# A two-layer attention and FFN kernel on one core: gate and up with own semaphores, one written order an engine from the end of phase one to the slots, first row maxima on other banks

## The chip, the cores and the metric

One core of a Trainium2 chip. The metric is the time of one execution on the device in microseconds (us); of several executions the median is taken. The kernel is written as one program an engine, with semaphores between them. The engines are TensorE (PE, matmuls; PEld its weight loads), VectorE (DVE), ScalarE (ACT), GpSimd (POOL) and SyncE (SP, which issues DMAs).

## What is computed

The input x has 32 sequences of 64 tokens, 256 wide (2048 tokens), beside a context of the same shape. Four residual layers follow each other:

```python
x = x + xattn0(layernorm(x), ctx)   # keys and values: ctx and new ones; wq, wk, wv, wo are 256x256
x = x + ffn0(layernorm(x))          # 8-bit rounded inputs, ternary weights; width 832
x = x + xattn1(layernorm(x), ctx)   # 8 heads of 8 in 64 channels over 256 positions, rotary
x = x + ffn1(layernorm(x))          # routing to one of 64 tiles of 4 channels, 16-step spline

# ffn0
gate = silu(bitlinear(x, w_gate)); up = bitlinear(x, w_up)
out = bitlinear(gate * up, w_down)   # bitlinear rounds x by its row's maximum to 127 steps
```

The second attention takes, for each row, the maximum of its scores before the exponentials.

## The kernel before

128 tokens are a tile, 16 in all; two tiles are a unit, 8 in all. x stays in SBUF (`xall`).

**Phase one** (layers 1 and 2) is software-pipelined over units. The step `unit(t)` exists on every engine: `a1_*` is the attention of unit t, the second norm and the quantization belong to t-1, and the FFN proper to t-2, in two halves j of one tile each. Units 3 to 6 are a Fori loop; units 7, 8 and 9 are written out behind it, 8 and 9 with an optional argument b. With b they also do the preparation of tile b (0 and 1) of the second attention. One half of the FFN is: `a2_r2` (L959) on TensorE, gate (bf16) into G and up (fp32) into U, 12 matmuls that wait for `xqT_ready`, `h_ready` and `xhT_ready` and raise `gateup_psum` once; `a2_silu` (L627) on ACT, tanh of G (L633), then a scaled copy of U (L635); on VectorE `a2_h` (L1398), h1 from both (L1404), h2 with G (L1407), and `a2_hquant`, six small steps from a row maximum (L1414) to the rounded hq (L1427); `a2_r4` transposes hq, `a2_hT` copies it, `a2_r5` makes the down product (L997), `a2_out` adds it to x (`x2_ready`). th, us, h1 and h2 exist once.

**Preparing a tile t** for the second attention: third norm (`norm_stats` on VectorE; `var_eps`, `rstd`, `shift3` L426 on POOL; `ln3_apply` L661 on ACT), `proj_q`, `proj_k`, `proj_v` on TensorE, `rope_out` (L670) and `cast` (L680) on ACT, `split` on POOL in four steps for q and for k (products with cosine and sine L411 and L412, sum L415, two differences L418 and L421: three bf16 parts of each number), then SP stores the parts in DRAM (L335, six DMAs) and spreads them back by head (L347, four). Rope output and sums lie where phase one had its attention weights (`wattn`). Tile 2 is prepared behind unit 9, after all of x2, and tile 0's eight row maxima (`score_max` L1064, `reduce_max` L1499) are mixed with it. POOL has the tiles one after another.

**The slots** 0 to 15 (`slot` on each engine) are a pipeline over tiles: in slot s the maxima of tile s+1, exponentials of tiles s-1 and s, value products of s-1 (L1107), output of s-2, routing of s-3 and s-4, preparation of s+3 and s+4. Score buffers are three pairs of PSUM banks (`SB`: twin, and the two halves of big, which are G and U in phase one); `score_buf` takes them in turn and `buf_wait` waits for the reader before. `max_turn` (L1077) turns the maxima of tile s, ACT copies them (`max_out` L692), SP writes them as a row. The fifth norm of tile s-3 is applied on VectorE (`ln5_apply`, L1535), between `den_inverse` and `normalize` (L1512); POOL's `scale5`, `shift5`, `signs` follow. Order and engine of each step are written out by hand in each slot function. Behind slot 15 comes a tail of routing and output.

## Time and profile before

| | us |
|---|---|
| median of 3 executions | 562.48 |
| lowest, highest | 561.69, 566.02 |
| the profiled execution | 571.13 |
| its span, first to last instruction | 569.1 |
| loop units 3 to 6, from one down product to the next | 23.5 each |
| slots 5 to 9, from one turn of maxima to the next | 14.8 each |

The profile is of one execution, the one of 571.13 us; 2.0 us of it lie around its span. "Busy" counts the time in which an engine executes; the granted clock is 1.00 at 2.4 GHz and 0.50 at 1.2 GHz, with values between for a stretch that had both. A bracket at the end of a timeline row is the engine's idle time before it and what ended it.

### The profile page before, as it was taken

The page shows a single profiled execution, that of the slowest core. Times are in us where ns is not written, and L with a number is a line of the kernel's source. Part 1 is how long each engine was busy: PE and PEld are TensorE (multiplying, and loading weights), DVE is VectorE, ACT ScalarE, POOL GpSimd, SP SyncE. Part 2 cuts the span into 40 slices and gives each one's busy share as a digit, 9 for nine tenths or more (in the row PEclk, how much of TensorE's full clock was granted, in tenths as well). Part 3 has the DMA queues.
Part 4 walks back from the last instruction along what each step waited for, and adds up shares of the span by engine and source line. Part 5 has one row for each costly group of instructions (what it writes and reads, how often), then busy time and mean ns, then how long its engine had stood idle before and what let it go on. Part 6 is the DMA issues. An engine that isn't in the chain of part 4 may idle for free.

```text
span 569.1 us, 10379 instructions
## 1 busy us (share of the span) xinstructions
PE 440.2 (77%) x3546; PEld 276.5 (49%) x3546; DVE 432.7 (76%) x979; ACT 305.1 (54%) x551; POOL 232.8 (41%) x391
## 2 busy tenths in 40 slices
PE   3797997889898977474489988889999889788130
PEld 2576675668676654342245544444444444335020
DVE  4557778776877776442678999999999998934876
ACT  1212432453444442442289888888888885664214
POOL 3000000000000011415556888888888873456410
PEclk9766978997999997875679999999999997878555
DMA  8931010101011000204324434444344431000004
GB/s 282 310 108 36 2 38 2 37 0 37 0 37 35 3 28 1 74 37 122 110 68 126 121 123 120 122 123 122 122 124 122 122 113 57 2 2 1 1 0 147
DMA packets 48219, 43.16 MB, mean 76 GB/s; under 512 B 4334, under 2 KB 44462, under 8 KB 48046
## 3 DMA queue, kind: packets, MB, share of 16 engines
q1 hardware_dynamic: 39213, 36.29, 20.8%
q10 hardware_dynamic: 8960, 6.29, 3.9%
q8 instruction: 25, 0.41, 0.3%
q14 instruction: 21, 0.16, 0.1%
HBM read 27.73 MB, written 14.68 MB: 75 GB/s over the span
## 4 chain that ended last, share of the span: by engine, by line
PE 46%; DVE 26%; issue 13%; ACT 9%; POOL 3%; DMA 1%; POOLq 1%; DVEq 0%; SPq 0%; ACTq 0%
DVE lookf L1499 11%; PE bank L1107 10%; PE big L968 8%; PE twin L935 3%; PE twin L924 3%; PE twin L876 3%; PE bank L1138 2%; PE twin L883 2%; PE big L1090 2%; PE bank L893 2%; PE big L1064 2%; DVE kT L1524 1%; ACT outf L633 1%; ACT outf L635 1%; ACT hqT L640 1%
## 5 line engine op out<-in xcount | busy, mean ns | idle before, releaser
L394 POOL TENSOR_TENSOR rs<-ve,halfneg 128x1 f32<-128x1 f32 (+1 forms) x64 | 38.5, 601 | 195.2 <-DVE ve L1318 193.1
L1499 DVE TENSOR_REDUCE lookf<-big 128x4 bf16<-128x1024 f32 x85 | 101.4, 1208 | 12.5 <-PE big L1064 12.0
L711 ACT ACTIVATE PB<-big 128x1024 f32<-128x1024 f32 x86 | 87.0, 1023 | 18.0 <-PE big L1090 17.5
L1107 PE MATMUL bank<-PB,VZ 128*32 128x256 f32 x1024 | 73.1, 408 | 1.0 <-ACT ob L704 1.0
L1499 DVE TENSOR_REDUCE lookf<-twin 128x4 bf16<-128x1024 f32 x43 | 51.9, 1208 | 10.3 <-PE twin L1064 9.9
L968 PE MATMUL big<-PB,xhT 128*128 128x416 f32 x128 | 51.2, 546 | 0.0
L711 ACT ACTIVATE PB<-twin 128x1024 f32<-128x1024 f32 x42 | 43.0, 1023 | 8.3 <-PE twin L1090 8.2
L633 ACT ACTIVATE outf<-big,aGh 128x832 f32<-128x832 f32 x16 | 15.3, 954 | 55.8 <-PE big L968 51.0
L1107 PEld LDWEIGHTS bank<-PB,VZ 128*32 128x32 f32 x1024 | 28.3, 114 | 30.8 <-issue 19.2
L1090 PE MATMUL big<-QS,KS 49*128 49x256 bf16 x344 | 34.4, 280 | 8.4 <-DVE lookf L1499 8.3
L411 POOL TENSOR_TENSOR wattn<-wattn,cos 128x256 f32<-128x256 f32 x32 | 23.7, 740 | 34.1 <-ACT wattn L670 34.1
L1064 PE MATMUL big<-KS,QS 48*128 48x256 bf16 x340 | 33.8, 285 | 3.5 <-DVE lookf L1499 2.0
L968 PEld LDWEIGHTS big<-PB,xhT 128*128 128x128 f32 x128 | 26.4, 208 | 19.0 <-issue 18.0
L680 ACT CAST parts<-wattn 128x256 bf16<-128x256 f32 x64 | 26.0, 407 | 17.1 <-POOL wattn L415 11.2
L1404 DVE SCALAR_TENSOR_TENSOR outf<-outf 128x832 f32<-128x832 f32 x16 | 16.4, 1025 | 21.4 <-ACT outf L635 15.5
L670 ACT ACTIVATE wattn<-bank,bias 128x256 f32<-128x256 f32 x60 | 25.5, 482 | 10.4 <-PE bank L1028 5.9
L1028 PE MATMUL bank<-xn,wqb 128*128 128x256 f32 x60 | 19.7, 457 | 12.2 <-ACT xn L661 12.2
L418 POOL TENSOR_TENSOR wattn<-wattn,parts 128x256 f32<-128x256 f32 x32 | 21.6, 674 | 17.5 <-ACT parts L680 16.7
L421 POOL TENSOR_TENSOR parts<-wattn,parts 128x256 bf16<-128x256 f32 x32 | 21.5, 673 | 15.9 <-ACT parts L680 15.9
L968 PE MATMUL big<-wgT,xqT 128*128 128x416 bf16 x64 | 15.9, 377 | 13.1 <-DVE outf L1407 13.1
L1090 PEld LDWEIGHTS big<-QS,KS 49*128 49x128 bf16 x344 | 13.6, 97 | 22.6 <-DVE lookf L1499 13.3
L415 POOL TENSOR_TENSOR wattn<-wattn 128x256 f32<-128x256 f32 x32 | 23.3, 730 | 1.6
(214 smaller groups left out, 1030.6 us busy)
## 6 DMA issues: line engine op xcount, KB each, us to landing
scr<-parts SPq DMA_DIRECT2D x32, 192.0 KB, 2.1
QS<-scr SPq DMA_DIRECT2D x32, 192.0 KB
KS<-scr SPq DMA_DIRECT2D x32, 192.0 KB
scr<-parts SPq DMA_DIRECT2D x32, 128.0 KB, 2.1
kT<-in_ctxT ACTq DMA_DIRECT2D x16, 128.0 KB, 2.4
vb<-in_ctx ACTq DMA_DIRECT2D x16, 128.0 KB, 2.7
PB<-in_slopes_row SPq DMA_DIRECT2D x1, 2048.0 KB, 9.0
cst<-in_ctx ACTq DMA_DIRECT2D x16, 128.0 KB, 4.0
```

The lines of the kernel that those rows point to most:

```text
L394: nc.gpsimd.tensor_tensor(rs, ve, halfneg[:, 0:w], ALU.pow).then_inc(sem[name + "_rstd"], 1)
L411: nc.gpsimd.tensor_tensor(rope[:, a, 0, :], rope[:, a, 0, :], cos[:, :], ALU.mult)
L415: nc.gpsimd.tensor_tensor(qk[:, a, :], rope[:, a, 0, :], rope[:, a, 1, :], ALU.add).then_inc(sem["qk_sum"], 1)
L418: nc.gpsimd.tensor_tensor(qkr[:, a, :], qk[:, a, :], parts[:, a, 0, :], ALU.subtract).then_inc(sem["rest1"], 1)
L670: last = nc.scalar.activation(rope[:, a, i, :], proj_bank(t)[:, i * D:(i + 1) * D], ACT.Identity, bias=bias[:, 2 * a + i:2 * a + i + 1])
L680: nc.scalar.copy(parts[:, a, i, :], (qkr if i else qk)[:, a, :]).then_inc(sem["part2" if i else "part1"], 1)
L711: nc.scalar.activation(PB[:, k, :], buf.rearrange("p s n -> p (s n)"), ACT.Exp, scale=float(HC) ** -0.5).then_inc(sem["exp_ready"], 1)
L968: last = mm(dst[:, f, :], src[:, c, j * P:(j + 1) * P], w[:, c, f * FH:(f + 1) * FH], start=c == 0, stop=c == DC - 1)
L1064: last = mm(buf[:, par, i * D:(i + 1) * D], QS[u][r:r + 48, b, pair, tt * P:(tt + 1) * P], KS[u][r:r + 48, b, pair, :], start=True, stop=True)
L1090: last = mm(buf[:, par, st * D:(st + 1) * D], KS[u][r:r + 49, b, pair, st * P:(st + 1) * P], QS[u][r:r + 49, b, pair, :], start=True, stop ...
L1107: last = mm(AV[32 * g:32 * g + 32, half * D:(half + 1) * D], VZ[u][:, st * 4 + g, at:at + 32], PB[:, 4 * half + g, par * 512 + st * D:par ...
L1499: V.tensor_reduce(col, buf.rearrange("p a (i n) -> p a i n", i=2), AX, ALU.max).then_inc(sem["max_ready"], 1)
```

## The change

1. In phase one `gateup_psum` is replaced by `up_psum` and `gate_psum`. TensorE does up first, when ACT has copied the last one, then gate, when h2 is done. ACT copies up first, then tanh. This holds in the loop too. In code, quantization and norm helpers are cut into single steps, `a1_s2` and `a1_qkv` into q, k and v.
2. Behind the loop, units 7 to 9, the preparation of tiles 0 to 2, and the eight maxima of tile 0 become one flat list of calls on each of VectorE, TensorE, ACT and POOL, mixed. TensorE's wait for all of `x2_ready` ahead of them is gone.
3. Tile 0's maxima use buffers 0, 0, 0, 0, 2, 1, 0, 2 (`HEAD`) with own waits, where it was the rotation; the down product of unit 7 goes to bankD both times (`down_bank`); `proj_q` and `proj_k` of tile 2 go to bankC.
4. In the slots the orders of all four engines are rewritten, and `ln5_apply` of tiles 0 to 12 moves to ACT, with a shift of its own on POOL; tiles 13 to 15 stay on VectorE.

The diff, cut to its core:

```diff
@@ TensorE
-            def a2_r2(t, j):
-                pe.wait_ge(sem["xqT_ready"], t + 1)
...
-                pe.wait_ge(sem["xhT_ready"], t + 1)
-                for w, src, dst in ((wgT, xqT, G), (wuT, xhT, U)):
...
+            def a2_up(t, j):
+                pe.wait_ge(sem["xhT_ready"], t + 1)
+                pe.wait_ge(sem["w_ready"], 3)
+                if not (isinstance(t, int) and t == 0 and j == 0):
+                    pe.wait_ge(sem["up_ready"], t * 2 + j)
...
+                last.then_inc(sem["up_psum"], 1)
+            def a2_gate(t, j):
+                pe.wait_ge(sem["xqT_ready"], t + 1)
+                pe.wait_ge(sem["w_ready"], 3)
+                if not (isinstance(t, int) and t == 0 and j == 0):
+                    pe.wait_ge(sem["h_ready"], t * 2 + j)
...
+                last.then_inc(sem["gate_psum"], 1)
@@ TensorE, score_max
-                buf_wait(here, m, 1)
-                buf = score_buf(here, m, 1)
+                if t > 0:
+                    buf_wait(here, m, 1)
+                elif m == 0:
+                    pe.wait_ge(sem["vz_ready"], 1)
+                    pe.wait_ge(sem["x2_ready"], NT - 3)
+                elif m in (4, 5):
+                    pe.wait_ge(sem["up_ready" if m == 4 else "h_ready"], NT)
+                else:
+                    pe.wait_ge(sem["max_ready"], m if m < 4 else m - 2)
+                buf = score_buf(here, m, 1) if t > 0 else SB[HEAD[m]]
@@ TensorE, behind the loop
-            unit(UNITS - 1)
-            unit(UNITS, 0)
-            unit(UNITS + 1, 1)
-            pe.wait_ge(sem["x2_ready"], NT)
-            proj_q(2)
-            for m in range(MAXG):
-                score_max(*tile(0, 0), m, -1)
-                if m == 2:
-                    proj_k(*tile(0, 2))
-            proj_q(3)
+            a1_s1(7); a2_up(5, 0); a2_gate(5, 0); a1_k(7); a1_v(7); a1_q(7); a2_gate(5, 1)
+            a2_r4(5, 0); a1_s3(7); a2_up(5, 1); a1_s4(7); a2_r5(5, 0); a1_s5(7); a2_r1h(6)
+            a2_r1(6); a1_s6(7); a2_up(6, 0); proj_q(0); a2_gate(6, 0); a2_r4(5, 1); a2_up(6, 1)
+            proj_k(0); a2_gate(6, 1); a2_r1h(7); a2_r5(5, 1); proj_v(0); a2_r4(6, 0); proj_q(1)
+            a2_up(7, 0); a2_r1(7); proj_k(1); a2_gate(7, 0); a2_r5(6, 0); a2_r4(6, 1); a2_up(7, 1)
+            proj_v(1); a2_gate(7, 1); score_max(0); proj_q(2); a2_r5(6, 1); score_max(1)
+            proj_k(2); a2_r4(7, 0); score_max(2); a2_r5(7, 0); score_max(3); score_max(4)
+            a2_r4(7, 1); a2_r5(7, 1); score_max(5); score_max(6); score_max(7); proj_q(3)
@@ ACT, behind the loop
-            unit(UNITS - 1)
...
-            unit(UNITS, 0)
-            unit(UNITS + 1, 1)
...
+            load_ctx(2); a1_head(7); a2_up(5, 0); a2_gate(5, 0); a1_v(7); a1_k(7); a1_q(7)
+            a2_hT(5, 0); a2_gate(5, 1); ln3_apply(0); a1_exp(7); a1_pT(7); a2_up(5, 1)
+            load_ctx(1); load_ctx(0); a1_oT(7); a2_xhT(6); a2_xqT(6); a2_up(6, 0); a2_gate(6, 0)
+            rope_out(0, 0); a2_hT(5, 1); cast(0, 0, 0); rope_out(0, 1); a2_up(6, 1); cast(0, 0, 1)
+            a2_gate(6, 1); ln3_apply(1); a2_xhT(7); cast(0, 1, 0); cast(0, 1, 1); v_out(0)
+            rope_out(1, 0); a2_hT(6, 0); a2_xqT(7); cast(1, 0, 0); a2_up(7, 0); a2_gate(7, 0)
+            rope_out(1, 1); a2_hT(6, 1); ln3_apply(2); cast(1, 1, 0); cast(1, 0, 1); a2_up(7, 1)
+            cast(1, 1, 1); v_out(1); a2_gate(7, 1); rope_out(2, 0); rope_out(2, 1); a2_hT(7, 0)
+            cast(2, 0, 0); cast(2, 1, 0); cast(2, 0, 1); cast(2, 1, 1); ln3_apply(3); load_ctx(3)
+            a2_hT(7, 1)
@@ VectorE, behind the loop: begins and ends
+            pair_bn("ln2", 6); h_up(5, 0); norm_bn("ln3", 0); h_gate(5, 0); hq_max(5, 0)
+            pair_aggr("ln2", 6); hq_clip(5, 0); hq_inverse(5, 0); hq_scale(5, 0); pair_var("ln2", 6)
+            norm_aggr("ln3", 0); hq_add(5, 0); hq_int(5, 0); quant_norm(6); quant_max(6); a1_max(7)
...
+            reduce_max(0, 0); h_up(7, 1); a2_out(6, 1); h_gate(7, 1); reduce_max(0, 1)
+            hq_max(7, 1); hq_clip(7, 1); reduce_max(0, 2); hq_inverse(7, 1); hq_scale(7, 1)
+            hq_add(7, 1); a2_out(7, 0); hq_int(7, 1); reduce_max(0, 3); reduce_max(0, 4)
+            a2_out(7, 1); reduce_max(0, 5); reduce_max(0, 6); reduce_max(0, 7)
@@ ACT, slot: new order
+                rope_out(s + 3, 0); max_out(s); ln5_apply(s - 3); soft(0); soft(1)
+                o_out(s - 2); rope_out(s + 3, 1); soft(2); cast(s + 3, 0, 0); soft(3)
+                load_ctx(s + 4); cast(s + 3, 1, 0); soft(4); soft(5); cast(s + 3, 0, 1)
+                route_sign(s - 3); soft(6); ln3_apply(s + 4); v_out(s + 2); cast(s + 3, 1, 1)
+                av_out(s - 1); soft(7)
@@ POOL, slot: new order
+                split(s+3, 0, 0); scale5; route_mask; split(s+3, 0, 1); var_eps("ln3"); split(s+3, 1, 0)
+                shift5; split(s+3, 1, 1); signs; split(s+3, 0, 2); add4; var_eps("ln4"); rstd("ln3")
+                rstd("ln4"); shift3; split(s+3, 1, 2); split(s+3, 0, 3); split(s+3, 1, 3)
+                var_eps("ln5"); rstd("ln5"); shift("ln5")
@@ VectorE, slot: new order
+                norm_bn("ln3"); route_key; den_inverse; route_best; normalize; route_onehot
+                maxima(0); norm_aggr("ln3"); maxima(1); maxima(2); residual; maxima(3)
+                norm_bn("ln4"); maxima(4); norm_aggr("ln4"); route_slice; maxima(5); route_tiles
+                ln4_apply; route_sums; ln5_bn; maxima(6); norm_aggr("ln5"); maxima(7); route_cluster
@@ TensorE, slot: new order
+                av_turn; max_turn; maxima(0); scores(0); scores(1); proj_k; o_turn; maxima(1)
+                scores(2); maxima(2); weighted(0, 2); out_proj; scores(3); maxima(3); weighted(2, 2)
+                maxima(4); scores(4); scores(5); weighted(4, 2); maxima(5); scores(6)
+                weighted(6, 2); proj_v; maxima(6); maxima(7); scores(7); proj_q
```

In this cut, calls stand several on a line, unit numbers stand for UNITS - 1 (7) to UNITS - 3 (5), and arguments that follow from the tile are left out.

## Rows read from the trace of the kernel before

**Rows 1.** Busy time in stretches (x instructions), from unit 7 to five steady slots.

```profile
core 0: us, PE busy (x) PEld busy (x) DVE busy (x) ACT busy (x) POOL busy (x), PEclk, DMA share, GB/s
184.00:207.00 23.00, 20.96 (x133) 15.72 (x131) 16.46 (x46) 10.92 (x20) 0.69 (x1) 1.00 0.08 25
207.00:257.50 50.50, 32.58 (x146) 20.03 (x143) 27.08 (x68) 18.96 (x32) 14.09 (x22) 0.80 0.10 33
257.50:281.00 23.50, 8.77 (x48) 4.58 (x48) 10.56 (x15) 5.36 (x13) 12.79 (x22) 0.65 0.39 116
184.00:281.00 97.00, 62.31 (x324) 40.34 (x321) 54.10 (x127) 35.24 (x65) 27.57 (x44) 0.81 0.17 51
338.20:411.80 73.60, 66.61 (x750) 35.01 (x750) 72.83 (x144) 62.27 (x110) 63.70 (x111) 1.00 0.40 118
```

**Rows 2.** Waits of 207 to 281.8: total us, times, longest.

```profile
POOL wattn L411 <- ACT wattn L670: 30.0, 4, 13.0
...
ACT outf L633 <- PE big L968: 19.8, 3, 8.3
...
PE bank L1028 <- ACT xn L661: 12.2, 2, 7.4
```

**Rows 3.** Timeline: start, duration, what; one half of the FFN, and up at full clock.

```profile
207.69 2.96 PE L968 MATMUL big<-PB,xhT 128*128 128x416 f32 x8
...
238.23 1.03 DVE L1404 SCALAR_TENSOR_TENSOR outf<-outf 128x832 f32<-128x832 f32 x1 [5.84 <-ACT outf L633]
...
240.57 1.55 PE L968 MATMUL big<-wgT,xqT 128*128 128x416 bf16 x4 [5.84 <-DVE outf L1407]
...
241.91 4.16 PE L968 MATMUL big<-PB,xhT 128*128 128x416 f32 x8
...
242.67 0.59 DVE L1427 TENSOR_SCALAR hq<-outf 128x832 bf16<-128x832 f32 x1
...
246.16 0.95 ACT L633 ACTIVATE outf<-big,aGh 128x832 f32<-128x832 f32 x1 [6.13 <-PE big L968]
...
248.05 1.02 DVE L1404 SCALAR_TENSOR_TENSOR outf<-outf 128x832 f32<-128x832 f32 x1 [4.79 <-ACT outf L635]
```

**Rows 4.** Timeline: unit 7's transposes, and unit 6's second-norm statistics.

```profile
183.52 0.60 PE L867 MATMUL twin<-ident,xn 128*128 128x128 f32 x4
...
184.46 0.74 DVE L1309 BATCH_NORM_STATS2 st<-xall 128x6 f32<-128x256 f32 x2
```

**Rows 5.** Single lines (min/median/max ns); L1535 in the slots (busy us, mean ns).

```profile
L1360 DVE TENSOR_SCALAR xn<-xall,mv,rs x16: 406/411/415, 37.0 to 210.1; 128x256 f32<-128x256 f32 x8, 128x256 f32 x8
...
L1535 DVE TENSOR_SCALAR kT<-kT,mv,rs 128x256 f32<-128x256 f32 x5 | 3.4, 680 | 0.0
...
L661 ACT ACTIVATE xn<-xall,nb,rs x16: 590/600/602, 212.5 to 448.1; 128x256 f32<-128x256 f32 x16
...
L426 POOL TENSOR_SCALAR nb<-mv,rs x16: 267/267/1130, 210.8 to 445.2; 128x1 f32<-128x1 f32 x16
...
L411 POOL TENSOR_TENSOR wattn<-wattn,cos x32: 721/730/896, 224.1 to 458.7; 128x256 f32<-128x256 f32 x32
```

**Rows 6.** Timeline: first turn of maxima, slot 0, and those of slots 5 and 9.

```profile
281.83 0.37 PE L1077 MATMUL bank<-identb,lookf 128*16 128x128 bf16 x2 [0.48 <-ACT wattn L670]
...
349.46 0.27 PE L1077 MATMUL bank<-identb,lookf 128*16 128x128 bf16 x2
...
408.62 0.27 PE L1077 MATMUL bank<-identb,lookf 128*16 128x128 bf16 x2
```

**Rows 7.** Timeline: tile 0's last part on POOL, its spread's last issue on SP.

```profile
236.51 0.67 POOL L421 TENSOR_TENSOR parts<-wattn,parts 128x256 bf16<-128x256 f32 x1 [0.51 <-ACT parts L680]
...
240.23 1.33 SPq L347 DMA_DIRECT2D KS<-scr  x2
```

**Rows 8.** Chain that ended last, in a steady slot.

```profile
351.95 0.07 DVE kT L1535
352.02 0.46 issue
```

606 lines of the change are left out of this document (453 added, 153 removed).

## Prediction

> **What bounds the kernel now.** I read the views in this order: busy time in stretches, the waits, the timeline, the chain that ended last.
>
> The stretches [rows 1] show three regimes. In the last loop-like unit (184 to 207) TensorE works 21.0 of 23 us at a full clock, and in the loop it is the bound. From 207 to 281 the FFN drains for two more units, and then tiles 2 and 0 are prepared for the slots; there TensorE works 32.6 of 50.5 and 8.8 of 23.5 us at a granted clock of 0.80 and 0.65, VectorE 27.1 and 10.6: nobody is the bound, latency is. In five steady slots (338.2 to 411.8) VectorE works 72.8 of 73.6 us: it is the bound there, with TensorE at 66.6, POOL at 63.7, ACT at 62.3.
>
> The waits of 207 to 281.8 [rows 2] say what the latency is: engines wait for each other in turn (POOL 30.0 us for ACT's rope output, ACT 19.8 us for gate and up, TensorE 12.2 us for the third norm's output). One half of the FFN [rows 3]: h2 is done at 240.3 and only then may TensorE start gate and up, 12 matmuls in one group; they last until about 246, ACT then runs tanh (0.95) and behind it the copy, VectorE starts the next half at 248.05. That is 7.7 us, of which VectorE has 2.9 us of work (up to hq at 243.26) and then 4.8 us of nothing.
>
> **The change part by part.**
>
> *Gate and up apart.* Up waits only for ACT's copy of the last up, gate for h2. After h2 there remain 4 bf16 matmuls (1.55 us at half clock [rows 3], 0.7 to 0.9 at full, being a quarter of 12's group) and tanh 0.95: 1.7 to 2.6 us instead of 7.7, and VectorE's own 2.9 us of quantization covers them. Up (2.96 us at full clock, 4.16 partly at half [rows 3]) and its copy move beside VectorE. In the Fori loop I count this as nothing: scores and the softmax's maximum stand behind the same matmuls on TensorE, which is busy 21 of 23 us [rows 1], and ACT's copy ran beside nothing that waited. Bounds 0 to -0.9 us a unit for four units (one ACT operation); I take 0, since TensorE's work is unchanged.
>
> *The lists.* From unit 7 on each engine has one order; it is all work that stands in 184 to 281 today. VectorE's sum there is 54.1 us [rows 1], eight maxima of tile 0 and the four norms of tiles 0 to 3 included. So it can't end before 184.0+54.1=238.1. TensorE's 62.3 us, partly at half clock, is some 55 at full clock: close to as long. To the 54.1 I add VectorE's idle time, found by walking the lists by hand with the durations of this trace, from the transposes at 183.5 [rows 4]:
> - h of unit 5 now stands second, behind the statistics that end at 185.2 [rows 4]. TensorE starts up at 184.1, up 2.8, gate 0.7, ACT's tanh ends at 188.8: 3.6 us idle, work that today fills it (quantization of unit 6) is late instead.
> - the second h of unit 5 waits for up, now behind the scores, and its copy behind the transposed probabilities: 1.0 us.
> - the first h of unit 7 waits for a tanh that ACT runs after an hT copy, a cast and the xqT copy: 2.0 us.
> - five short waits (score maximum, softmax sums, y, last down product, last tanh): 1.6 us.
>
> Sum 54.1+8.2=62.3, which gives 246.3. Three things are added. (1) Half clock: today's stretches had it [rows 1]; the new lists keep TensorE busy over 80% until about 232 and nearer 60% behind, so I add 2 us (bounds 0 and 8, the latter all of the last 20 us at half clock). (2) POOL's rope splits now run beside VectorE's quantization. A VectorE operation of the same shape takes 0.411 us where POOL is idle and 0.680 in the slots where it works, and POOL's 0.27 us shift took 1.13 when the two-input h operation of 238.23 ran [rows 3, 5]. 17 VectorE operations on two inputs or in SBUF alone lie beside POOL's splits: 17 times 0.27, some 0.8 of them hit: 4 us (bounds 0 and 12, by a whole 0.73 us of a POOL product each [rows 5]). (3) Hand-overs that a walk rounds away: 2 us (bounds 0 and 14, see the rivals). Lead-in ends at 254.3 against 281.8 [rows 6]: **27.5 us gained**.
>
> The Trainium skill (SBUF — State Buffer, Who interferes with whom) says that VectorE with two SBUF inputs, or in a two-port mode, and GpSimd lock each other out whole, whichever comes second. The pair 1.13 against 0.27 agrees. It speaks against this change, which puts both engines side by side; by the rule alone, without the average above, the term of 4 us would be up to 12, and the result 8 us later.
>
> What could be late in place of these: the DMAs of the parts. Tile 0's last difference now ends at about 221.5. Today it ended at 237.18 and the spread was issued by 241.56 [rows 7], 4.4 us; with some 2.5 us to land it is there at 228, before the two x2 (230.6) for which the first maximum waits. SP's queue keeps its order, store and spread of tiles 1 and 2 (parts at about 233 and 242) pass before the max rows of tile 0: tile 2's land by 249. The context loads move on ACT, 0.35 us each, into gaps. First maxima use the bank pair that the down product leaves, one after another (four on it, then one each on up and gate, one on the pair again): each waits for its forerunner's reduction, hidden by the FFN's steps that VectorE has between them; only the last down product shows, counted above.
>
> *Slots.* VectorE's fifth-norm application leaves it for tiles 0 to 12. In the chain it stands with 0.07 and 0.46 us [rows 8]; VectorE's 0.53 us go. On ACT it costs the 0.60 us of the equal operation less 0.09 overlap, on POOL a shift of 0.27 [rows 5], both unshown at that place. For a slot of 14.79 us ((408.62-349.46)/4 [rows 6]) loads become VectorE 14.1, TensorE 13.3, POOL 13.0, ACT 13.0 and its DMA issue 0.33. All below 14.3, so VectorE stays the bound. The new wait: ACT's exponentials queue behind the application, which waits for POOL's shift. VectorE ends the statistics before its last maximum, POOL needs 0.22+0.57+0.27, so the shift is there when the maximum's row is out; cost 0. The order inside the slot moves the first maximum behind 2.1 us of short operations; TensorE has the value rows' turn, the transposes and next tile's projection there. I take 0.45 of 0.53 us, for the 11 slots in which VectorE is full: **5.0 us** (bounds: +6.9 for 13 slots in full; below, the rivals). Slots 0 to 2, one at half clock, I count equal. The tail behind the last slot is untouched.
>
> **Sum.** 27.5+5.0=32.5. On the profiled execution, 571.1 us (span 569.1), this gives 538.6. It is 8.6 us above the median of 562.5; part of its half clock in 207 to 281 may be missing from the others, and can't be saved there. I take 1.5 us for that: 562.5-32.5+1.5= **531.5 us**.
>
> **The rivals.**
> - *The slots don't gain* (536.5 us): VectorE waits for the ring in which ACT applies the fifth norm, POOL scales, masks, adds, and only then makes the fourth norm's rstd. Counted from one last maximum to the next: 1.4 (ACT) + 9.1 (POOL, behind the rope's second output) + 3.7 (VectorE) = 14.2, equal to the new bound; a few tenths more and slots stay at 14.8. For: the closeness. Against: the walk meets VectorE on time. 0.15.
> - *The lists wait for each other* (545 us): an in-order list holds everything behind a late item, and my walk assumes each duration. If every engine's small delays add up, half of the 27.5 is lost: +13.8. For: ACT's list mixes waits for POOL (casts) with those for TensorE. Against: in the drain VectorE is 87% full by the walk, and others have room. 0.18.
> - *Slower* (575 us): in the slots POOL's ln5 operations stand behind three splits that wait for ACT's casts, and ACT's next exponentials behind the application that waits for POOL. Today POOL's wait for such a cast is 1.0 us a slot; if all three come late each time, 3 us a slot for 13 slots is 39 us: 562.5-27.5+1.5+39. It decides from 2.0 us a slot on (26 over 13). Against: both engines have 1.1 us to spare. 0.03.
> - *The lists don't overlap what they should* (557 us): waits on buffers (rope over the weights, h over th and us) keep today's order, only the split semaphore counts: 3 halves by 2. 0.04.
>
> **How the numbers follow.** Forecast 0.60, with its own range of 523 to 538 (clock 0 to 8, lock 0 to 8, slots 0.3 to 0.53). The range that holds 8 in 10: 519, if lock and clock cost nothing and slots give all, to 547, which takes in most of the second rival. About 1% (5.6 us) is what a measurement tells from no change. Faster by more: the first three cases, 0.93, and a share of the last, 0.94; same 0.03; slower 0.03.
>
> **What would show it.** Right: TensorE's first turn of the maxima (two matmuls) at 252 to 257 instead of 281.8; VectorE busy over 80% of 184 to 254; next h at most 3.5 us behind h2; tanh behind 4 matmuls; slots of 14.3 to 14.5 us. Wrong: VectorE idle in pieces of over 3 us behind 190, or POOL operations over 1 us in number (lock too small); exponentials on ACT waiting for the application, or the fourth norm's on VectorE waiting for POOL (rival one); a half clock over all of 230 to 270. A wait of the first score maximum on its spread would refute the DMA step.

## The result and the profile after

| | before | after |
|---|---|---|
| median of 4 executions, us | 564.25 (561.69 to 570.52) | 534.05 (533.37 to 534.20) |
| the profiled execution | 571.13 | 534.06 |
| its span | 569.1 | 532.3 |

The ratio is 0.9446, 95% interval 0.9401 to 0.9491. The forecast was 531.5 (519 to 547), so the time is 2.5 us above it. The experiments below ran in three sets, each beside its own runs of the kernel before (566.32, 566.57 and 567.44 us median), so they are compared by their ratios and by the stretches of their profiles.

Between landmarks of the timeline the 36.8 us between the two spans divide like this (us; a turn is the start of TensorE's two matmuls of the row maxima, as in [rows 6]):

| stretch | before | after | difference |
|---|---|---|---|
| start to unit 7's transposes | 183.52 | 178.58 | -4.9 |
| from there to the first turn (the lead-in) | 98.31 | 66.68 | -31.6 |
| slots 0 to 2 | 38.99 | 42.34 | +3.4 |
| slots 3 and 4 | 28.64 | 28.05 | -0.6 |
| slots 5 to 11 | 103.53 | 101.38 | -2.1 |
| slots 12 to 14 | 45.54 | 45.37 | -0.2 |
| the rest | 70.57 | 69.90 | -0.7 |

The first row can't be put down to the change. The loop's period is 23.47 in both (its first two steps take 27.88 and 26.10 before, 30.20 and 23.47 after, nearly the same together), and 4.6 of the 4.9 us lie ahead of it: unit 3's transposes start at 82.60 before and at 77.97 after, but `act_ln5` and `warm` below, which have the new loop too, have them at 82.45 and 82.51. Kernels with the new loop reach unit 7's transposes between 177.9 and 183.0, the two profiled ones with the old loop at 183.5 and 183.9; a small gain of the loop isn't ruled out by that, and none is shown.

The stretches of the kernel after, which answer to [rows 1]: unit 7 with TensorE as the bound, the drain, its end, the whole lead-in, seven steady slots. The columns are those of [rows 1].

```profile
184.00:207.00 23.00, 22.08 (x127) 15.78 (x127) 20.21 (x65) 11.68 (x22) 5.72 (x9) 1.00 0.04 12
207.00:231.00 24.00, 20.11 (x122) 13.24 (x120) 22.13 (x43) 15.98 (x32) 19.22 (x27) 1.00 0.35 100
231.00:245.26 14.26, 8.37 (x53) 5.01 (x54) 12.18 (x18) 5.09 (x10) 6.20 (x10) 0.69 0.54 162
178.58:245.26 66.68, 55.98 (x325) 37.70 (x324) 56.15 (x129) 35.13 (x66) 31.14 (x44) 0.93 0.28 81
315.65:417.00 101.35, 88.77 (x1050) 50.28 (x1050) 100.86 (x198) 90.15 (x161) 91.13 (x163) 1.00 0.40 119
```

In 207 to 231 VectorE works 22.1 of 24 us, where it had 27.1 of 50.5. The largest piece of the lead-in's gain lies behind the last addition to x, on which unit 7's last down product ends. In the kernel before it is

```profile
257.34 0.48 DVE L1433 SCALAR_TENSOR_TENSOR xall<-bank,bD,xall 128x256 f32<-128x256 f32 x1 [3.87 <-PE bank L997]
```

and the first turn follows 24.0 us behind its end, since tile 2's preparation and all of tile 0's maxima come only then. After, the last addition (at 240.94, below) ends 3.8 us ahead of the turn. Over the lead-in its busy time is about what it was (55.02 us in 183.52 to 281.83, now 56.15), and its idle time fell from 43.3 to 10.5 us. The long waits of [rows 2] are gone.

The timeline of the kernel after, one half of the FFN as in [rows 3] and VectorE's idle times over 1 us (in brackets, with what ended them):

```profile
182.92 0.95 ACT L691 ACTIVATE outf<-big,aGh 128x832 f32<-128x832 f32 x1
183.90 1.03 DVE L1611 SCALAR_TENSOR_TENSOR outf<-outf 128x832 f32<-128x832 f32 x1 [3.79 <-ACT outf L691]
...
195.57 1.02 DVE L1611 SCALAR_TENSOR_TENSOR outf<-outf 128x832 f32<-128x832 f32 x1 [1.22 <-issue]
...
215.00 1.02 DVE L1617 TENSOR_TENSOR outf<-big,outf 128x832 f32<-128x832 f32 x1
...
219.45 0.87 PE L1085 MATMUL big<-wgT,xqT 128*128 128x416 bf16 x4
...
220.37 0.95 ACT L691 ACTIVATE outf<-big,aGh 128x832 f32<-128x832 f32 x1
221.35 1.03 DVE L1611 SCALAR_TENSOR_TENSOR outf<-outf 128x832 f32<-128x832 f32 x1 [1.25 <-ACT outf L691]
...
238.95 1.89 PE L1116 MATMUL bank<-wdT,hqT 104*128 104x256 bf16 x8 [1.10 <-ACT hqT L696]
...
240.94 0.48 DVE L1671 SCALAR_TENSOR_TENSOR xall<-bank,bD,xall 128x256 f32<-128x256 f32 x1 [1.99 <-PE bank L1116]
```

Gate is 4 matmuls of 0.87 us together, tanh starts 0.05 us behind it and the next h 0.03 us behind tanh. That holds for the durations. The next h still starts 5.3 us behind the end of h2 here (216.02 to 221.35; 5.3 to 9.4 over the five pairs), but VectorE works in most of it. The holes named in the prediction (3.6, 1.0, 2.0 us and five small ones) are seen at 183.90, 195.57 and 221.35 with 3.79, 1.22 and 1.25 us. The last down product costs 1.99 instead of some 0.3.

The price of VectorE and POOL side by side, VectorE's quantization in the lead-in of the kernel after (mean ns behind the comma):

```profile
L1650 DVE TENSOR_SCALAR outf<-outf,hm 128x832 f32<-128x832 f32 x6 | 4.9, 812 | 0.1
L1657 DVE TENSOR_SCALAR hq<-outf 128x832 bf16<-128x832 f32 x6 | 4.3, 719 | 0.1
L1588 DVE TENSOR_SCALAR xh<-xn,ainv 128x256 f32<-128x256 f32 x4 | 1.8, 538 | 0.0
...
L1572 DVE TENSOR_SCALAR xn<-xn,ascale 128x256 f32<-128x256 f32 x4 | 1.7, 454 | 0.0
L1560 DVE TENSOR_SCALAR ascale<-arec 128x2 f32<-128x2 f32 x2 | 0.9, 434 | 0.0
```

The same operations had 653, 594, 433, 346 and 169 ns before. With two more (222 to 413 ns, and the two-input h, 1025 to 1061) they sum to 3.7 us more. That is a sum of record lengths, and records of neighbours overlap: VectorE's busy time, which counts an overlap once, grew by only 1.1 us (55.02 to 56.15), with one maximum less (some 1.2 us) and one statistics more (some 0.4) among it, so by some 1.9 for equal work. POOL's first product of the rope went from 773 to 974 ns.

### The profile page after: what moved, and what is told of

It reads as the page before. It is cut to its first block, busy times and chain, and to the rows that moved or that the text cites. A ratio compares the mean times of both kernels' runs of the same rounds, so it can differ in the third digit from the quotient of the medians.

```text
span 532.3 us, 10448 instructions
## 1 busy us (share of the span) xinstructions
PE 423.1 (79%) x3546; PEld 270.7 (51%) x3546; DVE 430.3 (81%) x966; ACT 310.5 (58%) x564; POOL 238.7 (45%) x404
## 3 DMA queue, kind: packets, MB, share of 16 engines
HBM read 27.73 MB, written 14.68 MB: 80 GB/s over the span
## 4 chain that ended last, share of the span: by engine, by line
PE 39%; DVE 31%; issue 15%; ACT 10%; POOL 3%; DMA 1%; POOLq 1%; DVEq 0%; SPq 0%; ACTq 0%
DVE lookf L1741 12%; PE bank L1236 5%; PE big L1074 4%; ACT PB L774 3%; PE big L1193 3%; PE twin L1032 2%; PE twin L1043 2%; PE twin L977 2%; PE big L1219 2%; PE bank L1267 2%; PE twin L988 2%; PE bank L1001 2%; POOL rs L406 1%; DVE st L1718 1%; PE bank L1158 1%
## 5 line engine op out<-in xcount | busy, mean ns | idle before, releaser
L1741 DVE TENSOR_REDUCE lookf<-big 128x4 bf16<-128x1024 f32 x83 | 99.9, 1211 | 10.3 <-PE big L1193 9.6
L1741 DVE TENSOR_REDUCE lookf<-twin 128x4 bf16<-128x1024 f32 x45 | 54.5, 1211 | 3.7 <-PE twin L1193 3.3
L1074 PE MATMUL big<-PB,xhT 128*128 128x416 f32 x128 | 47.5, 514 | 0.0
L423 POOL TENSOR_TENSOR wattn<-wattn,cos 128x256 f32<-128x256 f32 x32 | 24.8, 774 | 24.0 <-ACT wattn L726 23.9
L396 POOL TENSOR_SCALAR ve<-mv 128x1 f32<-128x1 f32 x48 | 11.3, 235 | 46.3 <-DVE mv L1730 44.4
L1074 PEld LDWEIGHTS big<-PB,xhT 128*128 128x128 f32 x128 | 23.6, 190 | 15.8 <-issue 15.5
L433 POOL TENSOR_TENSOR parts<-wattn,parts 128x256 bf16<-128x256 f32 x32 | 22.9, 715 | 8.1 <-ACT parts L736 8.0
L424 POOL TENSOR_TENSOR wattn<-wattn,sin 128x256 f32<-128x256 f32 x32 | 23.2, 726 | 0.0
L1219 PEld LDWEIGHTS big<-QS,KS 49*128 49x128 bf16 x344 | 15.2, 98 | 14.8 <-issue 6.7
L430 POOL TENSOR_TENSOR wattn<-wattn,parts 128x256 f32<-128x256 f32 x32 | 22.1, 691 | 1.4 <-ACT parts L736 1.4
```

Of the source, the lines that this page charges most:

```text
L423: nc.gpsimd.tensor_tensor(rope[:, a, 0, :], rope[:, a, 0, :], cos[:, :], ALU.mult)
L424: nc.gpsimd.tensor_tensor(rope[:, a, 1, :], rope[:, a, 1, :], sin[:, :], ALU.mult).then_inc(sem["rope_mul"], 1)
L1074: last = mm(U[:, f, :], xhT[:, c, j * P:(j + 1) * P], wuT[:, c, f * FH:(f + 1) * FH], start=c == 0, stop=c == DC - 1)
L1219: last = mm(buf[:, par, st * D:(st + 1) * D], KS[u][r:r + 49, b, pair, st * P:(st + 1) * P], QS[u][r:r + 49, b, pair, :], start=True, stop ...
L1741: V.tensor_reduce(col, buf.rearrange("p a (i n) -> p a i n", i=2), AX, ALU.max).then_inc(sem["max_ready"], 1)
```

## The experiments

### Gate and up alone, and the lists without them

`sem_only`: the kernel before with part 1 of the change (a2_up and a2_gate in the place of a2_r2 and a2_silu, in the loop and behind it), all else as before.

```diff
-                    a2_r2(t - 2, 0)
+                    a2_up(t - 2, 0)
+                    a2_gate(t - 2, 0)
```

> The kernel before, with gate and up on own semaphores (up first on TensorE and on ACT) and nothing else. Theory: the loop's period stays at 23.5 us, since TensorE is its bound; in units 8 and 9 the h of a half no longer stands behind 12 matmuls, so three to four of VectorE's waits of 4 to 6 us lose 2 to 3 us each: the first turn of maxima comes 6 to 10 us earlier, ratio to before 0.982 to 0.990. Rival A, the semaphores give nothing without the lists, since ACT, TensorE and POOL stand in turn anyway: ratio 0.997 to 1.003. Rival B, part of the change's gain lies in the loop: a period under 23.3 us.

Measured: 556.92 us, ratio 0.9813 [0.9746, 0.9880], whose interval lies on both sides of 2%. Lead-in 91.48 us (before 98.31), loop period 23.47 as before. The turn comes earlier by the forecast 6 to 10 us and rival B (a gain in the loop) isn't seen. The ratio stands for some 10 us and the lead-in for 6.8 of them; the rest isn't behind the first turn (287.44 us in all, before 287.27), and the stretch ahead of the lead-in varies by that much.

`joined`: the kernel after, but up also waits for h2 again.

```diff
@@ a2_up, TensorE
                     pe.wait_ge(sem["up_ready"], t * 2 + j)
+                    pe.wait_ge(sem["h_ready"], t * 2 + j)
```

> The changed kernel, but up also waits for h2 as gate does; the lists stay. Theory: in the lists up's 8 matmuls (2.8 us) again stand between h2 and tanh for the halves of units 6 and 7, where VectorE has 2.9 us of work of its own to cover them: 1 to 2.5 us for each of four halves, 4 to 9 us later than the changed kernel, ratio to before 0.952 to 0.961. Rival A, the lists hide it wholly: as the changed kernel, 0.943 to 0.948. Rival B, the own semaphores are the larger part of the gain: 0.97 or more.

Measured: 542.64 us, 0.957 [0.9495, 0.9645], as the theory had it. Lead-in 74.14 us. The lead-in of `sem_only` by busy time (columns of [rows 1]):

```profile
177.88:269.36 91.48, 61.05 (x329) 39.37 (x328) 56.28 (x129) 36.31 (x66) 28.55 (x45) 0.85 0.19 57
```

The three groups of VectorE with most idle time in the lead-in of `joined` (idle us and what ended it behind the last bar):

```profile
L1612 DVE SCALAR_TENSOR_TENSOR outf<-outf 128x832 f32<-128x832 f32 x6 | 6.2, 1040 | 8.1 <-ACT outf L691 6.8 <-issue 1.2
L1742 DVE TENSOR_REDUCE lookf<-twin 128x4 bf16<-128x1024 f32 x5 | 6.1, 1215 | 2.5 <-PE twin L1194 2.5
L1672 DVE SCALAR_TENSOR_TENSOR xall<-bank,bD,xall 128x256 f32<-128x256 f32 (+1 forms) x5 | 2.4, 479 | 5.1 <-PE bank L1117 5.1
```

The semaphores are worth 6.8 us with the old order and 7.5 with the new; the lists are worth 24.2 without the semaphores (98.31 to 74.14). The two parts add (6.8 + 24.2 = 31.0 of 31.6). In `joined` VectorE waits 1.9 us more for tanh (8.1 against 6.2), 3.1 more for the down product (5.1 against 2.0) and 2.5 for the first tile's scores, where it had no such wait in the kernel after: 7.5 together. The late gate and up hold everything behind them on TensorE's list.

Of the 24.2 us, 20.2 lie behind the last addition to x: from its end to the first turn it is 24.0 us before, 23.9 in `sem_only`, and 3.8 in `joined` and in the kernel after. Whether the mixing needed every engine's list, or how much TensorE's dropped wait for all of x would have given alone, wasn't run.

### The slots

`old_slots`: the lists of the slots on all four engines as before, with the fifth norm on VectorE; the new lead-in stays. `ln5_vector`: the new slots, but `ln5_apply` back on VectorE.

```diff
@@ ln5_vector, VectorE's slot
                     route_best(s - 4)
+                if route:
+                    ln5_apply(s - 3)
@@ ACT's slot
-                if 0 <= s - 3 and s < NT:
-                    ln5_apply(s - 3)
```

> The changed kernel with the slots of the kernel before on all four engines, and the fifth norm's application on VectorE throughout. Theory: the new slots gain 0.3 us in each of the slots from the fourth on (3 to 4 us), and lose 3 us in slots 0 to 2, where the clock is at half and maxima wait behind more work of TensorE: the two cancel, ratio 0.942 to 0.950, slots 5 to 12 at 14.8 us, slots 0 to 2 together 39 to 40 us. Rival A: slots 0 to 2 are slow only because the half clock lasts a slot longer, in either order; then they stay at 42 us, and the ratio is 0.950 to 0.954. Rival B, the forecast's: the new slots give 5 us, ratio 0.954 or more.

> The changed kernel with its new slot orders, but the fifth norm's application of tiles 0 to 12 on VectorE, ahead of the output's normalization. Theory: VectorE is full in the slots; it gets 0.68 us of work back, and route_key, which runs 0.59 us in the changed kernel and 0.32 before, goes back only in part, since it still stands beside POOL's products: slots of 14.8 to 15.0 us where they are 14.45, 4 to 6 us later, ratio 0.952 to 0.957. Rival A (the lock is a sum that moves from one VectorE operation to another): slots of 14.6 to 14.75, 1.5 to 3.5 us later, 0.947 to 0.952. Rival B, the ring over ACT costs what the move saves: within 1 us of the changed kernel.

A steady slot is the mean of slots 5 to 11 here and below; in the kernel after it is 14.48 (slot 5 14.68, the others 14.45).

Measured: `old_slots` 532.36 us, 0.9399 [0.9329, 0.9469], steady slot 14.78, slots 0 to 2 38.57; `ln5_vector` 536.41 us, 0.9485 [0.9411, 0.9559], steady slot 14.72, slots 0 to 2 42.36. Of `old_slots`, both rivals fell (slots 0 to 2 don't stay at 42, and the new slots don't give 5 us). Of `ln5_vector`, rival A came: slots of 14.6 to 14.75, where the theory had 14.8 to 15.0.

So the new slots as a whole give nothing: `old_slots` isn't slower than the kernel after. From the first turn to slot 12 its profile has 170.7 us against 171.8. Behind slot 11 it has 3.9 us less too (111.4 against 115.3), with lists that need 116.1 in the kernel before; its granted clock was 1.00 in slot 14, against 0.78 in the kernel after, so those 3.9 us are not put down to the order. With the old order ahead of them, the 0.30 us a steady slot divide into 0.06 by the order and 0.24 by the move; the next two runs show that the other way round they divide otherwise. The new order costs 3.8 us in slots 0 to 2 of these profiles, whose clocks differ (see below).

`mixed`: the old lists in slots 0 to 2 (with ln5's move), the new ones from slot 3. `act_ln5`: the old lists in all slots, with ln5's move alone.

```diff
@@ act_ln5, against the kernel before's slots: ACT
                     max_out(s)
+                if 0 <= s - 3 and s < NT:
+                    ln5_apply(s - 3)
@@ VectorE
-                if route:
-                    ln5_apply(s - 3)
@@ POOL, end of the slot
+                if 0 <= s - 2 < NT - 3:
+                    shift("ln5", 1, mv5, s - 2)
```

> The changed kernel, with slots 0 to 2 in the order of the kernel before and slots 3 to 15 in the new one. Theory: the new order loses in the first three slots because it puts the turn of the maxima, which waits for ACT to read the last projection, ahead of the maxima, and at half clock that projection takes 2.1 us; with the old order there slots 0 to 2 take 38.5 to 39.5 us instead of 42.3, and the later slots stay at 14.45: 3 to 4 us faster than the changed kernel, ratio to before 0.934 to 0.941. Rival: what is gained there is only put off, since slots 3 and 4 (14.0 and 14.05, under the 14.45 of the rest) caught up with it; then under 1.5 us of it remain.

> The changed kernel with the slots' four old lists, except that the fifth norm's apply stays on ScalarE (behind the maximum's drain) and its shift on POOL (last). Theory A (the new order of the slots is worth nothing of its own; the 0.33 us a slot are ln5's move): a steady slot of 14.45 to 14.5 us, the first three slots 38.2 to 38.6, all 16 starts apart from the last ones as in the mixed kernel, ratio to before 0.935 to 0.941. Theory B (the old order can't use the time that VectorE gets back, TensorE or ScalarE is late instead): a steady slot of 14.7 to 14.8, ratio 0.940 or above.

Measured: `mixed` 533.44 us, 0.9421 [0.9374, 0.9468], slots 0 to 2 38.18, steady slot 14.49; `act_ln5` 532.32 us, 0.9358 [0.9326, 0.9391], slots 0 to 2 38.71, steady slot 14.28. In `mixed` slots 0 to 2 came as forecast (4.2 us less than in the kernel after, and slots 3 and 4 didn't eat it), but the time didn't: the ratio is 0.25% lower, inside both intervals, where 3 to 4 us were expected. For `act_ln5` theory A named 14.45 to 14.5: neither theory held for the steady slot, since with the norm on ACT the new order costs 0.20 us a slot. With the norm on VectorE it had given 0.06. Seen from the other side, the move gives 0.50 us in the old order (14.78 to 14.28) and 0.24 in the new one (14.72 to 14.48). `act_ln5` is the best of the simple versions: one edit less than the change and 0.9% below it (by the two ratios; their intervals just part).

`rotation` below, of the same set and with the new slots, has 534.77 us and 0.9438.

What the order costs there is read in VectorE's groups over seven steady slots. The kernel after (315.65 to 417.00; mean ns behind the comma):

```profile
L1808 DVE TENSOR_SCALAR vb<-key,kmax 128x64 f32<-128x64 f32 x7 | 4.9, 699 | 0.0
L1799 DVE SCALAR_TENSOR_TENSOR key<-tsc,key 128x64 f32<-128x64 f32 x8 | 4.7, 587 | 0.0
...
L1766 DVE TENSOR_SCALAR kT<-xall,mv,rs 128x256 f32<-128x256 f32 x7 | 4.2, 601 | 0.0
```

The same three operations in `act_ln5` (320.49 to 420.45):

```profile
L1761 DVE TENSOR_SCALAR kT<-xall,mv,rs 128x256 f32<-128x256 f32 x7 | 5.3, 752 | 0.5
...
L1803 DVE TENSOR_SCALAR vb<-key,kmax 128x64 f32<-128x64 f32 x7 | 3.6, 521 | 0.0
...
L1794 DVE SCALAR_TENSOR_TENSOR key<-tsc,key 128x64 f32<-128x64 f32 x7 | 1.5, 208 | 0.0
```

`light_after` and `light_before`: the kernels after and before, in which POOL's five rope operations of tile 3 and later work on 8 of their 256 columns; that part of the result is left out, the order and the semaphores stay.

```diff
+                w = D if t < 3 else 8
...
-nc.gpsimd.tensor_tensor(qk[:, a, :], rope[:, a, 0, :], rope[:, a, 1, :], ALU.add)
+nc.gpsimd.tensor_tensor(qk[:, a, 0:w], rope[:, a, 0, 0:w], rope[:, a, 1, 0:w], ALU.add)
```

> The changed kernel; from tile 3 on POOL's rope products, sums and differences work on 8 of 256 columns, so queries and keys of those tiles are not computed in the others. Theory (VectorE and POOL lock each other): POOL is idle most of a slot, VectorE's route_key, route_onehot and ln4_apply fall from 0.59, 0.70 and 0.60 us to about 0.2, 0.25 and 0.41, and the steady slot from 14.45 to 13.4 to 13.8 us. Rival: the durations are the operations' own, they and the slot stay within 0.1 us.

> The same cut of POOL's work in the kernel before. Theory: ln5_apply 0.68 to about 0.41 us, ln4_apply 0.71 to 0.41, route_onehot 0.63 to 0.25, and the slot from 14.79 to 13.8 to 14.1 us; the distance to light_after, 0.35 to 0.45 us a slot, is then the bare price of the fifth norm's application on VectorE. Rival (the lock is a sum that passes from one operation to the next): without it both kernels differ by the full 0.53 us of the forecast or more.

Measured, one execution each, so their times say nothing: `light_after` 532.07 us, steady slot 14.01; `light_before` 568.03 us, steady slot 14.17 (before 14.79). The rows of key, onehot and ln4 fell as the theory had it and refute the rival by which their lengths are their own. Three forecasts missed: the slot of `light_after` (13.4 to 13.8), the fifth norm's application in `light_before` (0.69 us instead of 0.41), and the distance between the two slots (0.16 instead of 0.35 to 0.45). VectorE's three operations in `light_after`, over its seven steady slots:

```profile
L1767 DVE TENSOR_SCALAR kT<-xall,mv,rs 128x256 f32<-128x256 f32 x7 | 3.0, 422 | 0.0
L1809 DVE TENSOR_SCALAR vb<-key,kmax 128x64 f32<-128x64 f32 x7 | 1.7, 246 | 0.0
L1800 DVE SCALAR_TENSOR_TENSOR key<-tsc,key 128x64 f32<-128x64 f32 x8 | 1.7, 210 | 0.0
```

The fifth norm's application in `light_before`, and what POOL does beside it, a product of the routing that this cut leaves whole:

```profile
380.22 0.64 POOL L433 TENSOR_TENSOR wk<-kT,vb 128x256 f32<-128x256 f32 x1 [1.10 <-DVE vb L1567]
...
380.32 0.69 DVE L1536 TENSOR_SCALAR kT<-kT,mv,rs 128x256 f32<-128x256 f32 x1
```

So its 0.69 us are no proof that it is long by itself, and `light_before` doesn't give its bare price. Set side by side (mean ns a slot, then us a slot):

| | key | onehot | ln4 | ln5 | sum | VectorE idle | steady slot |
|---|---|---|---|---|---|---|---|
| before | 321 | 626 | 709 | 680 | 2336 | 0.15 | 14.79 |
| `old_slots` | 318 | 622 | 706 | 681 | 2327 | 0.16 | 14.78 |
| `ln5_vector` | 551 | 604 | 582 | 487 | 2224 | 0.07 | 14.72 |
| after | 587 | 699 | 601 | on ACT | 1887 | 0.07 | 14.48 |
| `act_ln5` | 208 | 521 | 752 | on ACT | 1481 | 0.23 | 14.28 |
| `light_before` | 216 | 239 | 405 | 691 | 1551 | 0.22 | 14.17 |
| `light_after` | 210 | 246 | 422 | on ACT | 878 | 0.57 | 14.01 |

So 1.0 of the 1.9 us that these three take in the kernel after is waiting for POOL. The move takes 0.68 us off VectorE, and the new order gives 0.23 of them back: it puts route_key, which had hardly waited, beside a rope product. In the new order the application itself had been shorter (487 against 681 ns), so moving it saved less. Among the three kernels with the norm on ACT the slot follows the sum plus VectorE's idle time: from after to `light_after` 1.01 less work and 0.50 more idle time make 0.51 (measured 0.47), from after to `act_ln5` 0.41 and 0.16 make 0.25 (measured 0.20). Against the kernels with the norm on VectorE the sum overstates: from before to after it falls by 0.45, VectorE's busy time by only 0.23 (14.64 to 14.41 a slot), since records overlap and others grew. In `light_after` VectorE is no longer the whole bound: of its 0.57 us of idle time, 0.41 wait for TensorE's maxima. Without its idle time the slot would be 13.4 us, as forecast.

The Trainium skill (SBUF — State Buffer, Who interferes with whom) says that operations of VectorE with two SBUF inputs, or in a two-port mode, lock with POOL, that reductions don't, and that the order of issue decides who waits. The kinds agree: the maxima (PSUM to SBUF reductions) take 1206 ns beside the full POOL and 1215 beside the light one, while the two-input key takes 587 against 210. That either engine can be the one that waits agrees with the lead-in, where rows of both grew; which of two overlapping operations was issued first wasn't read. That the neighbours decide is what the rows of `act_ln5` show: the same operations with the old lists on all four engines, 0.4 us less.

### Slots 0 to 2 and the clock

`warm`: the kernel after, with matmuls of 512 columns whose results are overwritten, put where TensorE waits for h, the projections or the maxima at the end of the lead-in (21 of them), and three ahead of each of slot 0's maxima.

```diff
@@ TensorE, behind the loop
+            pe.wait_ge(sem["h_ready"], NT)
+            warm(big[:, 0, :], 6)
             a2_r4(UNITS - 1, 1)
```

> The changed kernel with 21 more matmuls (128 x 512, results unused, into banks that are free) where TensorE waits between the maxima of tile 0 and unit 7's last products, and 3 more ahead of each of the maxima of slot 0. Theory: the granted clock falls at 236.8 because TensorE is half idle from 230 on, and stays at half for 27 us; kept busy it stays at full, the last down product and slots 0 and 1 lose their half-clock length: the first turn 1 to 2 us earlier, slots 0 to 2 at 38 to 40 us instead of 42.3, in all 3 to 5 us faster. Rival A: the clock falls nevertheless, and the added matmuls at half clock (0.43 us each) cost 2 to 8 us. Rival B: the clock stays, but slots 0 to 2 are bound by the order of the work and not by TensorE: under 1 us gained.

Measured: 534.14 us, 0.941 [0.9346, 0.9474], which can't be told from the kernel after, where 3 to 5 us were expected. Its profile does have 3.8 us less: lead-in 65.07 us, slots 0 to 2 40.15. Two stretches of `warm`, at the end of the lead-in and in slot 0, with a granted clock of 1.00 (the first of the last three numbers):

```profile
231.00:245.00 14.00, 12.40 (x93) 7.25 (x95) 13.19 (x20) 6.64 (x13) 10.11 (x14) 1.00 0.62 179
245.00:259.60 14.60, 12.88 (x88) 5.51 (x89) 11.68 (x14) 6.95 (x14) 7.51 (x13) 1.00 0.24 78
```

Slots 0 to 2 of the kernel after in the same view, clock 0.78:

```profile
245.26:287.60 42.34, 38.07 (x359) 20.59 (x359) 31.90 (x44) 32.40 (x56) 25.48 (x45) 0.78 0.33 99
```

The half clock at the end of the lead-in costs 1.6 us (66.68 against 65.07).

`rotation` puts the first tile's eight maxima back in the old rotation of banks.

```diff
-        HEAD = (0, 0, 0, 0, 2, 1, 0, 2)
+        HEAD = (0, 2, 1, 0, 2, 1, 0, 2)
```

> The changed kernel with the first tile's eight maxima back in the old rotation of banks (0,2,1,0,2,1,0,2) and their waits to match. Theory A (my forecast: the first banks are worth nothing, since the last down product and VectorE's reduces end the lead-in): lead-in within 0.5 us of 66.7 and the time within 1 us of the changed kernel's. Theory B (the four maxima on bank 0 let scores start while unit 7's gate and up still hold the others): lead-in 1.5 to 3 us longer.

Measured: 534.77 us, 0.9438 [0.9400, 0.9476], lead-in 66.42 us. The first banks are worth nothing, as theory A has it. Its slots 0 to 2 took 39.60; its profiled execution had the full clock back sooner. By granted clock in the 14 us behind the first turn (two halves of 7 us):

| | lists of slots 0 to 2 | clock | slots 0 to 2 |
|---|---|---|---|
| before, `sem_only` | old | 0.74, 0.52 | 38.99, 38.97 |
| `old_slots`, `act_ln5` | old | 0.50, 0.67 | 38.57, 38.71 |
| `mixed` | old | 0.88, 0.63 | 38.18 |
| `rotation` | new | 0.89, 0.63 | 39.60 |
| `joined` | new | 0.70, 0.55 | 42.10 |
| after, `ln5_vector` | new | 0.50, 0.50 | 42.34, 42.36 |

At a like clock the new order costs 1.4 us in these slots where the clock starts nearly full (`rotation` against `mixed`), and 3.1 where it is lower (`joined` against before). The 3.6 to 3.8 us between the kernel after and `old_slots` or `act_ln5` are at unlike clocks: theirs was back sooner (0.67 against 0.50 in the second half), and whether the old order brought it back is open. `warm` stays at 40.15 with a full clock, its own matmuls in slot 0 included. In these profiles the old lists' slots hardly go with the clock (38.2 to 39.0), the new ones' do (39.6 to 42.4). The rows show how the new order makes the maxima wait behind TensorE's projection and ACT's reading of it. In the kernel after:

```profile
242.16 2.08 PE L1149 MATMUL bank<-xn,wqb 128*128 128x256 f32 x4
...
244.27 0.84 ACT L726 ACTIVATE wattn<-bank,bias 128x256 f32<-128x256 f32 x2 [5.38 <-PE bank L1149]
...
245.26 0.37 PE L1206 MATMUL bank<-identb,lookf 128*16 128x128 bf16 x2 [1.02 <-ACT wattn L726]
245.56 0.61 PE L1193 MATMUL big<-KS,QS 48*128 48x256 bf16 x4
...
246.21 1.22 DVE L1741 TENSOR_REDUCE lookf<-big 128x4 bf16<-128x1024 f32 x1 [0.97 <-PE big L1193]
```

The projection takes 2.08 us at half clock; ACT's rope output stands ahead of the maximum's drain, TensorE's turn waits 1.02 us for it, and the maxima, now behind the turn, reach VectorE 0.97 us late. Over slots 0 to 2 this wait is 8.2 us on one buffer, against 4.8 in `mixed`. That group of VectorE in the kernel after:

```profile
L1741 DVE TENSOR_REDUCE lookf<-big 128x4 bf16<-128x1024 f32 x16 | 19.1, 1217 | 8.2 <-PE big L1193 8.2
```

And in `mixed`, over its slots 0 to 2:

```profile
L1877 DVE TENSOR_REDUCE lookf<-big 128x4 bf16<-128x1024 f32 x16 | 19.3, 1219 | 4.9 <-PE big L1274 4.8
```

### The hole at h(5,0), and everything together

`quant_first`: VectorE quantizes unit 6 ahead of h(5,0), into the 3.8 us hole.

```diff
             pair_bn("ln2", UNITS - 2)
-            h_up(UNITS - 3, 0)
+            pair_aggr("ln2", UNITS - 2)
+            pair_var("ln2", UNITS - 2)
             norm_bn("ln3", 0)
+            quant_norm(UNITS - 2)
+            quant_max(UNITS - 2)
+            h_up(UNITS - 3, 0)
             h_gate(UNITS - 3, 0)
```

> The changed kernel with VectorE's statistics and quantization of unit 6 ahead of unit 5's h(5,0) (and unit 6's rstd ahead of var_eps of tile 0 on POOL), into the 3.8 us in which VectorE waits for the tanh. Theory A (VectorE's list bounds the lead-in, and a hole in it costs its length): the hole goes, the lead-in is 63 to 64 us instead of 66.7, the ratio to before 0.937 to 0.942. Theory B (the chain of unit 5's h and down product is as late as VectorE's list): the hole comes back later, at the transposed h, the statistics of unit 7 or the last down product; lead-in 66 to 67, time as the changed kernel's.

Measured: 533.62 us, 0.9393 [0.9358, 0.9429]; lead-in 66.40 us. The lead-in is theory B's. The ratio would fit theory A's range, but its interval meets that of the kernel after, so the lead-in decides: theory A fell. In its timeline VectorE's idle times over 0.9 us are:

```profile
184.01 1.02 DVE L1611 SCALAR_TENSOR_TENSOR outf<-outf 128x832 f32<-128x832 f32 x1 [0.99 <-ACT outf L691]
...
190.85 0.42 DVE L1509 TENSOR_REDUCE nmax<-bank 128x2 f32<-128x256 f32 x1 [1.82 <-PE bank L1014]
...
195.39 1.03 DVE L1611 SCALAR_TENSOR_TENSOR outf<-outf 128x832 f32<-128x832 f32 x1 [1.38 <-issue]
...
221.19 1.02 DVE L1611 SCALAR_TENSOR_TENSOR outf<-outf 128x832 f32<-128x832 f32 x1 [1.25 <-ACT outf L691]
...
240.78 0.48 DVE L1671 SCALAR_TENSOR_TENSOR xall<-bank,bD,xall 128x256 f32<-128x256 f32 x1 [1.99 <-PE bank L1116]
```

The hole shrinks by 2.8 us and comes back as 1.8 at unit 7's score maximum, in small pieces beside it. h(5,0) itself starts where it did, counted from the transposes (5.32 us against 5.32 behind them). In 184 to 207 TensorE works 22.08 of 23 us: it is the bound there, and VectorE's list only from about 207 on.

`best_mix`: `quant_first`, `mixed` and the lead-in's part of `warm` together.

> Together: unit 6's quantization first, the old lists for slots 0 to 2, the new ones from slot 3, and products into free banks that keep TensorE busy while it waits late in the lead-in. If the terms add up (quantization first 3 us, full clock in the lead-in 1.6, old lists in slots 0 to 2 some 3.5): 8 us below the changed kernel, 525 to 527 us, ratio to before 0.925 to 0.932. If the holes only move: 529 to 532, ratio 0.936 to 0.940.

Measured: 530.49 us, 0.9336 [0.9306, 0.9366]. Lead-in 64.73, slots 0 to 2 39.43, steady slot 14.48. The sum of terms named (525 to 527) isn't reached: the quantization gives 0.3 instead of 3, the clock its 1.6, and the slots 2.9, with the clock at 0.98 and 0.50 in the first two stretches of 7 us. The time is that of the other forecast (529 to 532). It can't be told apart from `act_ln5` (0.9358). The old lists in all slots with the matmuls of `warm` weren't tried.

## Why the prediction was right, and where not

**What bounds the kernel.** Right for the drain before (latency, nobody the bound) and for the steady slots. For the new lead-in I summed VectorE's list throughout; TensorE's "close to as long" 55 us (55.98 measured) is what decides in its first third. The sum is right because the holes that I took over from the walk are where VectorE waits for TensorE.

**Gate and up apart.** "1.7 to 2.6 us instead of 7.7" is right for the two operations: gate 0.87, tanh 0.95. The sign "next h at most 3.5 us behind h2" didn't come (5.3 to 9.4): VectorE puts its own work and a few holes there. Worth 6.8 us alone; the fourth rival, by which only this would count, had put it at some 6. In the loop it is nothing, as said: 23.47 in both.

**The lists.** Forecast 70.8 us from transposes to first turn, measured 66.68, so 31.6 us gained in the place of 27.5. By terms:

| term | forecast | measured |
|---|---|---|
| VectorE's work and lock | 54.1 (54.6 from 183.5 on) + 4 | 56.15 busy |
| idle times walked | 8.2 | 10.5, with the next two |
| half clock | 2 | 1.6, by `warm` |
| hand-overs | 2 | not seen |

So 2.4 of the 4.1 us that the lists gave beyond the forecast are work and lock taken too high, and 1.7 are idle time (12.2 forecast with clock and hand-overs, 10.5 measured). The lock's term was right as a growth of rows (3.7 us) and about twice too high as busy time (4 for some 1.9). Its price of 0.27 us an operation is the kernel's own average beside POOL, and `light_before` bears it out only as a price of neighbours: there the application still took 0.69 beside a product of the routing. Five POOL operations out of 44 took over 1 us (up to 1.53). The half clock is not a term of its own on top of the walk: it sits in the last down product (1.89 us for 8 matmuls, 1.04 to 1.05 at full clock) and the 1.99 us hole behind it. The rival by which the lists wait for each other (half of the gain lost) didn't come; nor did a wait on the DMAs (the first score maximum, at 225.57, waits for nothing). VectorE is busy for 84% of the lead-in, and behind 190 its longest hole is 1.99 us. The first turn, at 245.26, is ahead of the forecast 252 to 257, by more than the 4.9 us of the first row.

**Slots.** This is the step that failed: "I take 0.45 of 0.53 us, for the 11 slots in which VectorE is full", 5.0 us. The whole from first turn to slot 15 is 216.70 before and 217.14 after. Two terms were mis-sized. The steady slot gained 0.31 instead of 0.45, and slots 3 to 14 together 2.9 us: the move alone gives 0.51 (`act_ln5`, close to the 0.53 of the chain [rows 8]), and the order takes 0.20 back. I had priced the order by "TensorE has the value rows' turn, the transposes and next tile's projection there", and not the other neighbours that VectorE's operations get on POOL, though I had the lock's price from [rows 5] and used it for the lead-in. "Slots 0 to 2, one at half clock, I count equal" was wrong by 3.4 us: TensorE's projection stands ahead of the maxima in the new order, and is long at half clock. The rival "slots don't gain" gave the right number (536.5 for a gain of nothing) by another mechanism; the ring over ACT and POOL that it named isn't seen, VectorE is idle 0.07 us a slot.

**The sum.** 31.6 gained for 27.5 and 0 for 5.0: two errors of opposite sign, +4.1 and -5.0, which leave 0.9 us. That they cancel is luck: by the lists as measured and the slots as forecast it would have been 527.4. The rest of the 2.5 us is the level: the median of before was 562.48 when the forecast was made and is 564.25 to 567.44 in the four sets since, and 0.9446 of 562.48 is 531.3. The 1.5 us that the forecast adds because the profiled execution was a long one are shown by no run: no profile is of a 562 us execution of this kernel, and `light_before` (568.03 us), whose lead-in is before's, has 98.44 for it, as long as before's 98.31.

**The slower rival** (POOL's fifth norm behind waits for the casts) is refuted: 14.3 to 14.5 us a slot, none above 14.7 in the steady ones.

## What to carry to other kernels

When work of several phases is mixed by hand, walk the fullest engine's list and add its holes; but check in each third which engine is the fullest, since a hole filled on the other one only moves. Price a new order on VectorE by its neighbours on GpSimd as well: here it gave back 0.2 of 0.5 us a slot with every operation unchanged. And run the parts one by one: the move of one operation without the new order was better than the whole.
